# Scan stage: one scan instruction over three channel blocks for 9 of 16 states, with statistics, y and residuals moved in the order of VectorE

**Trace summary.** One profiled execution on the slowest core, in us unless ns is written; L12 is line 12 of the kernel. 1 busy time (PEld: TensorE's weight loads), 2 busy tenths in 40 slices (PEclk: granted clock), 3 DMA queues, 4 the chain that ended last, 5 costly groups with the idle time before them and its releaser, 6 DMA issues. The chain is left out here.

```text
span 9992.6 us, 127174 instructions
## 1 busy us (share of the span) xinstructions
PE 8306.1 (83%) x37557; PEld 5054.1 (51%) x37557; DVE 7459.1 (75%) x8825; ACT 4684.6 (47%) x9720; POOL 5005.5 (50%) x1965
## 2 busy tenths in 40 slices
PE   7999999996666664888888888888888888889999
PEld 4666666665554552444444444444444444456666
DVE  3555555555999997999999999998999999933333
ACT  1222222224555553555555555555555555534444
POOL 0000000003766664788788787887878878800000
PEclk9999999998888886999999999999989999989999
DMA  5656666563232322222222222222222222234444
GB/s 138 156 143 151 151 146 156 142 151 71 63 82 68 77 77 72 69 72 77 70 70 77 69 73 74 72 76 68 73 76 71 71 75 71 71 108 124 125 119 116
DMA packets 333310, 952.60 MB, mean 95 GB/s; under 512 B 69200, under 2 KB 201200, under 8 KB 310896
## 3 DMA queue, kind: packets, MB, share of 16 engines
q1 hardware_dynamic: 310576, 789.77, 30.9%
q0 software_dynamic: 11264, 77.21, 3.3%
q10 hardware_dynamic: 10752, 77.10, 2.3%
HBM read 778.67 MB, written 165.21 MB: 94 GB/s over the span
## 5 line engine op out<-in xcount | busy, mean ns | idle before, releaser
L1643 POOL TENSOR_TENSOR l_hc<-l_h,l_crep 128x1176 f32<-128x1176 f32 x1024 | 2737.7, 2681 | 896.9 <-DVE l_h L1682 443.3
L433 PE MATMUL l_psum_conv<-l_hi,l_toep 112*128 112x432 f16 (+8 forms) x9600 | 2587.3, 332 | 10.5 <-issue 8.2
L1470 PE MATMUL l_psum_y<-l_hc,l_ident 128*128 128x392 f32 x6168 | 2232.5, 504 | 121.6 <-DVE l_y L1688 119.3
L1682 DVE TENSOR_TENSOR_SCAN l_h<-l_decay,l_state,l_psum_dub 128x392 f32<-128x392 f32 x2016 | 1930.1, 1013 | 22.0
L1470 PEld LDWEIGHTS l_psum_y<-l_hc,l_ident 128*128 128x128 f32 x6168 | 1207.9, 198 | 1040.8 <-issue 274.5
L433 PE MATMUL l_psum_conv<-l_lo,l_toep 112*128 112x416 f16 (+5 forms) x4800 | 1591.6, 332 | 0.0
L912 POOL TENSOR_TENSOR l_acc<-l_acc,l_prod 96x1568 f32<-96x1568 f32 x224 | 1014.3, 4530 | 535.7 <-ACT l_prod L1028 520.2
L1555 ACT ACTIVATE l_decay<-l_delta,l_aneg 128x392 f32<-128x392 f32 x2313 | 1261.4, 610 | 3.2 <-POOL l_delta L1599 2.5
L433 PEld LDWEIGHTS l_psum_conv<-l_hi,l_toep 112*128 112x128 f16 x9600 | 947.6, 99 | 612.8 <-issue 17.4
L1665 DVE TENSOR_TENSOR l_psum_dub<-l_du,l_psum_b 128x1176 f32<-128x1176 f32 x768 | 1064.5, 1386 | 75.8 <-POOL l_du L1604 36.8
L389 POOL DMA_DIRECT2D l_x<-in_x x32 | 16.5, 516 | 1984.4 <-DVEq L648 1929.8
(11 more groups left out here) (227 smaller groups left out, 12468.1 us busy)
## 6 DMA issues: line engine op xcount, KB each, us to landing
l_toep<-taps_l SPq DMA_DIRECT2D x384, 645.8 KB
l_crep<-bc_seq SPq DMA_DIRECT2D x1028, 196.0 KB, 3.4
l_toep<-taps_l SPq DMA_DIRECT2D x384, 173.2 KB
l_brep<-bc_seq SPq DMA_DIRECT2D x514, 98.0 KB, 3.2
l_x<-x SPq DMA_DIRECT2D x132, 294.0 KB, 4.7
x<-l_xo SPq DMA_DIRECT2D x130, 294.0 KB, 3.5
l_x<-in_x POOLq DMA_DIRECT2D x32, 1176.0 KB, 8.4
x<-l_out ACTq DMA_DIRECT2D x32, 1176.0 KB, 8.7
```

The costliest lines, as they stand in the source:

```text
L433: last = mm(CV[j][:, i0 * B:(i0 + n) * B], rows_[:, r * PITCH:r * PITCH + OUT], img[:, p, i0 + d:i0 + d + n, c * B:(c + 1) * B], start=(d ...
L1470: last = mm(Yb[k][:, 0:TS], ident[:], hc[:, n % RING, k, :], start=(n == 0), stop=(n == NST - 1))
L1643: nc.gpsimd.tensor_tensor(hc[:, n % RING], h[:, n % 4], crep[:, q % CRING, n % CN, :].unsqueeze(1).to_broadcast([128, ND, TS]), ALU.mult). ...
L1682: v.tensor_tensor_scan(h[:, n % 4, k, :], decay[:, nth(n) % 4, k, :], Db[:, k, 0:TS], start, ALU.mult, ALU.add).then_inc(h_done, 1)
```

**Old kernel.**

| what | value |
|---|---|
| time, median of 3 runs | 9994.01 us (9993.47 to 10000.96) |
| the profiled execution | 9994.31 us, its span 9992.6 us |
| busy over the whole span | PE 83%, DVE 75%, ACT 47%, POOL 50% |
| granted TensorE clock, mean | 0.923 of full speed |
| scan, L1682 | 2016 of 392 columns with a carried state, 1013 ns each |
| scan of pooled states, L1680 | 672, 1013 ns each |
| product of B and du, L1665 | 768 of 1176 columns, 1386 ns each |
| product of h and C on GpSimd, L1643 | 1024, 2681 ns each |
| product of B and du on GpSimd, L1626 | 256, 2683 ns each |
| sum of the states on TensorE, L1470 | 6168 matmuls, 2232.5 us busy |

**Reference program.**

```
seq   = norm(x) as (image, pixel, channel)
proj  = seq @ W_proj.T + b_proj          # 192 x_in, 192 delta, 16 Bm, 16 Cm
delta = softplus(delta + dt_bias);  A = -exp(A_log)      # A: (192, 16)
def step(h, inp):                        # over the pixels, for 16 states n
    d_t, x_t, b_t, c_t = inp
    h = exp(d_t[..., None] * A) * h + (d_t * x_t)[..., None] * b_t[:, None, :]
    y_t = einsum('bdn,bn->bd', h, c_t)
    return (h, y_t)
out = (ys + x_in * D) @ W_out.T + b_out
```

**Patch.**

- For the states 0, 1, 2, 4, 5, 8, 9, 12 and 13 (`fused`) the three blocks of 393 columns lie in one row and are scanned by one instruction. Each block begins with a column whose decay is 0 and whose input is the kept state (in `du`, times a 1 that the spread of B has there), so the scan starts anew from it. The products of these states lie in a row that crosses the PSUM banks.
- ScalarE writes that first column (`first_column`) for all 12 states that aren't pooled, between their decays, and `drive` waits for it. The decays of state 3 wait for the whole scan of state 2.
- `statistics` is called before the scan of state 3 of the next step; `finish_y` before the scan of the fifth state (n = 4), and each residual after its scan instead of before it.
- TensorE: the fourth projection is issued at n = 4 instead of 5 (the others stay), and at n = 4 the spread stands before the sum. `hc` has 8 buffers instead of 4, `u` 2 instead of 4.
- ScalarE: the next step's `normalise` is called at n = 13 instead of at n = 0.

```diff
--- before.py
+++ after.py
...
+TE = TS + 1
...
-RING = 4
+RING = 8
...
-        decay = sb("decay", [128, 4, ND, TS])
-        h = sb("h", [128, 4, ND, TS])
+        decay = sb("decay", [128, 4, ND, TE])
+        h = sb("h", [128, 4, ND, TE])
+        zero = sb("zero", [128, ND])
...
-        Db = ctx.enter_context(nc.psum_tensor("l2_psum_dub", [128, ND, 512], F32))
+        dub = ctx.enter_context(nc.psum_tensor("l2_psum_dub", [128, ND * 512], F32))
+        row = dub[:, 0:ND * TE]
+        Db = dub[:].rearrange("p (k x) -> p k x", k=ND)
...
-        ISSUE = (1, 2, 3, 5, 6, 7, 9, 11, 13, 15)
+        ISSUE = (1, 2, 3, 4, 6, 7, 9, 11, 13, 15)
...
+        def fused(n):
+
+            return not pooled(n) and n not in (6, 10, 14)
...
-                mm(Bb[:, 0:TS], sel[:, n, :], bcs[:, j % 2, :], start=True, stop=True).then_inc(b_done, 1)
+                mm(Bb[:, 0:TE], sel[:, n, :], bcs[:, j % 2, :], start=True, stop=True).then_inc(b_done, 1)
...
+            pe.sem_inc(y_done, RING - BACKLOG)
...
+                        if n == BACKLOG:
+                            spread(i, j, n + 1)
                         add_state(i, *divmod(j * NST + n - BACKLOG, NST))
-                        if not pooled(n):
+                        if not pooled(n) and n != BACKLOG:
                             spread(i, *divmod(j * NST + n + 1 + pooled(n + 1), NST))
...
 
-                act.wait_ge(h_done, at(i, j, NST * ND, n * ND + 5 * ND))
-                a_(state[:, n, :], h[:, n % 4, :, TS - 1], ACT.Copy).then_inc(state_kept, 1)
-
-            def decays(i, j, n):
+                act.wait_ge(h_done, at(i, j, NST * ND, (n + 5) * ND))
+                a_(state[:, n, :], h[:, n % 4, :, TE - 1], ACT.Copy).then_inc(state_kept, 1)
+
+            def first_column(i, j, n):
+
+                act.wait_ge(dub_done, at(i, j, NV, nth(n) + 1))
+                if j % STEPS == 0:
+                    a_(du[:, j % 2, :, 0], zero[:], ACT.Copy).then_inc(first_set, 1)
+                else:
+                    act.wait_ge(state_kept, i * (STEPS * NST - 1) + ((j - 1) * NST + n + 1))
+                    a_(du[:, j % 2, :, 0], state[:, n, :], ACT.Copy).then_inc(first_set, 1)
+
+            def decays(i, j, n, k):
 
                 m = nth(n)
-                if n == 0:
+                if n == 0 and k == 0:
                     act.wait_ge(delta_du, at(i, j, 2, 1))
-                if not isinstance(i, int):
+                if k == 0 and not isinstance(i, int):
                     before, turn = state_of((m - 4) % NV), (m - 4) // NV
-                    act.wait_ge(h_done, at(i, j + turn, NST * ND, before * ND + 5 * ND))
-                for k in range(ND):
-                    a_(decay[:, m % 4, k, :], delta[:, j % 2, k, :], ACT.Exp, scale=aneg[:, k, n:n + 1]).then_inc(decay_done, 1)
+                    act.wait_ge(h_done, at(i, j + turn, NST * ND, (before + 5) * ND))
+                a_(decay[:, m % 4, k, 1:TE], delta[:, j % 2, k, :], ACT.Exp, scale=aneg[:, k, n:n + 1]).then_inc(decay_done, 1)
 
             def decay_psum(i, j, n, k):
 
-                act.wait_ge(h_done, at(i, j, NST * ND, (n - 1) * ND + k + 1 + 4 * ND))
+                act.wait_ge(h_done, at(i, j, NST * ND, (n + 4) * ND if fused(n - 1) else (n + 3) * ND + k + 1))
                 a_(Db[:, k, 0:TS], delta[:, j % 2, k, :], ACT.Exp, scale=aneg[:, k, n:n + 1]).then_inc(decayp_done, 1)
 
             act.wait_ge(consts, 16 * 9)
             a_(aneg[:], alog[:], ACT.Exp).then_inc(soft, 1)
-            act.wait_ge(ready, 7)
+            act.wait_ge(ready, 12)
             normalise(0, 0)
             for n in range(PREP):
                 keep(0, 0, n)
             softplus(0, 0)
             middle_part(0, 0)
+            normalise(0, 1)
             for n in range(ODD - 1):
-                decays(0, 0, n)
+                for k in range(ND):
+                    decays(0, 0, n, k)
+            first_column(0, 0, 0)
             with act.Fori(0, PAIRS) as i:
                 for j in range(STEPS):
                     for n in range(NST):
                         if n > 0 or j > 0:
                             keep_state(i, *divmod(j * NST + n - 1, NST))
                         if not pooled(n + 3):
-                            decays(i, *divmod(j * NST + n + 3, NST))
-                        if n == 0:
-                            normalise(i, j + 1)
+                            decays(i, *divmod(j * NST + n + 3, NST), 0)
+                            decays(i, *divmod(j * NST + n + 3, NST), 1)
+                        if not pooled(n + 1):
+                            first_column(i, *divmod(j * NST + n + 1, NST))
+                        if not pooled(n + 3):
+                            decays(i, *divmod(j * NST + n + 3, NST), 2)
                         if n == 4:
                             softplus(i, j + 1)
                         if n == 8:
                             middle_part(i, j + 1)
-                        if pooled(n + 1):
+                        if n == 13:
+                            normalise(i, j + 2)
+                        if pooled(n + 1) and not fused(n):
                             decay_psum(i, j, n + 1, 0)
                         if n + 1 in ISSUE[:PREP]:
                             keep(i, j + 1, ISSUE.index(n + 1))
                         if pooled(n + 1):
-                            decay_psum(i, j, n + 1, 1)
-                            decay_psum(i, j, n + 1, 2)
+                            for k in range(0 if fused(n) else 1, ND):
+                                decay_psum(i, j, n + 1, k)
 
...
                 if n == 0:
                     dve.wait_ge(delta_du, at(i, j, 2, 2))
                 dve.wait_ge(b_done, at(i, j, NV, nth(n) + 1))
-                dve.wait_ge(h_done, at(i, j, NST * ND, n * ND + 4 * ND))
-                v.tensor_tensor(Db[:, :, 0:TS], du[:, j % 2], Bb[:, 0:TS].unsqueeze(1).to_broadcast([128, ND, TS]), ALU.mult).then_inc(dub_done, 1)
+                dve.wait_ge(first_set, at(i, j, NV, nth(n) + 1))
+                dve.wait_ge(h_done, at(i, j, NST * ND, (n + 4) * ND))
+                v.tensor_tensor(row.rearrange("p (k x) -> p k x", k=ND) if fused(n) else Db[:, :, 0:TE], du[:, j % 2], Bb[:, 0:TE].unsqueeze(1).to_broadcast([128, ND, TE]), ALU.mult).then_inc(dub_done, 1)
 
             def scan(i, j, n):
-                dve.wait_ge(hc_done, at(i, j, NST, n + 1))
+                dve.wait_ge(hc_done, at(i, j, NST, n + 1 + RING - 4))
                 if j * NST + n >= 4:
                     dve.wait_ge(state_kept, i * (STEPS * NST - 1) + (j * NST + n - 3))
                 if pooled(n):
                     dve.wait_ge(dubp_done, at(i, j, NP, n // ODD + 3))
+                    for k in range(ND):
+                        start = 0.0 if j == 0 else state[:, n, k:k + 1]
+                        dve.wait_ge(decayp_done, at(i, j, NP * ND, n // ODD * ND + k + 1))
+                        v.tensor_tensor_scan(h[:, n % 4, k, 1:TE], Db[:, k, 0:TS], dubp[:, k, :], start, ALU.mult, ALU.add).then_inc(h_done, 1)
                 else:
                     dve.wait_ge(decay_done, at(i, j, NV * ND, nth(n) * ND + ND))
                     dve.wait_ge(dub_done, at(i, j, NV, nth(n) + 2))
-                for k in range(ND):
-                    start = 0.0 if j == 0 else state[:, n, k:k + 1]
-                    if pooled(n):
-                        dve.wait_ge(decayp_done, at(i, j, NP * ND, n // ODD * ND + k + 1))
-                        v.tensor_tensor_scan(h[:, n % 4, k, :], Db[:, k, 0:TS], dubp[:, k, :], start, ALU.mult, ALU.add).then_inc(h_done, 1)
+                    if fused(n):
+                        v.tensor_tensor_scan(h[:, n % 4].rearrange("p k x -> p (k x)"), decay[:, nth(n) % 4].rearrange("p k x -> p (k x)"), row,
+                                             0.0, ALU.mult, ALU.add).then_inc(h_done, ND)
                     else:
-                        v.tensor_tensor_scan(h[:, n % 4, k, :], decay[:, nth(n) % 4, k, :], Db[:, k, 0:TS], start, ALU.mult, ALU.add).then_inc(h_done, 1)
+                        for k in range(ND):
+                            start = 0.0 if j == 0 else state[:, n, k:k + 1]
+                            v.tensor_tensor_scan(h[:, n % 4, k, 1:TE], decay[:, nth(n) % 4, k, 1:TE], Db[:, k, 1:TE], start, ALU.mult, ALU.add).then_inc(h_done, 1)
 
             def finish_y(i, j):
 
                 dve.wait_ge(y_done, at(i, j + 1, NST, RING))
                 for k in range(ND):
-                    v.scalar_tensor_tensor(ys[:, k, :], u[:, j % 4, k, :], vec[:, k, 3:4], Yb[k][:, 0:TS], ALU.mult, ALU.add).then_inc(ys_done, 1)
+                    v.scalar_tensor_tensor(ys[:, k, :], u[:, j % 2, k, :], vec[:, k, 3:4], Yb[k][:, 0:TS], ALU.mult, ALU.add).then_inc(ys_done, 1)
 
...
+            v.memset(decay[:, :, :, 0], 0.0).then_inc(ready, 1)
...
+            v.memset(bcs[0:2 * BROWS // 2, :, 0], 1.0).then_inc(ready, 1)
...
                     for n in range(NST):
```

(76 more changed lines are left out.)

**Outcome.** The kernel now needs 3.5% less time.

The changed kernel takes 9639.71 us, median of 4 runs (9637.0 to 9643.01), against 9993.74 us, median of 4 (9987.1 to 10000.96): 354 us less, ratio 0.9646 with a 95% interval of 0.9629 to 0.9662. The profiled execution took 9643.01 us, its span 9641.3 us; the mean granted clock of TensorE rose from 0.923 to 0.936.

The account below looks back on a forecast made before the run. VectorE was taken to set the pace, busy 4361.94 of 4800 us in the scan stage. 5.4 + 2.0 - 1.0 = 6.4 us a step, times 64 = 410 us, gave 9584 us, between 9500 and 9730.

Parts of the forecast that it names:

- my own low case: Whole sum: the long scan saves nothing and new waits cost 3 us a step, leaving a gain of 154 us.
- The waits for the sum and for the output projection would go, 5.4 us a step: VectorE before `finish_y` and the residuals: the sum's 228.7 us and most of 116.2 us go, 3.6 + 1.8 us a step.
- Nine long scans would save 2.0 us a step: VectorE's scans: nine triples of 2.87 us become single scans of about 2.65 us, 0.22 us saved each.
- New waits would cost 1 us a step: Waits that come back, from TensorE waiting longer for y at the fifth state: 1 us a step lost.
- The chain I named: TensorE waits for y, may run slow behind it, and delays the projection ScalarE keeps ahead of state 7's decays.
- The scans of state 3 might wait by the same chain: State 3 was said to have the same chain as state 7; no size of its own, 1 us a step for new waits.
- The first columns might hold up the products: ScalarE's copy before each product delays VectorE 0.65 us at 12 products, scans save nothing: about 10148 us; slower 0.03.
- the forecast's three terms: Per step: 5.4 us of VectorE's waits gone, 2.0 us saved by long scans, 1.0 us lost to new waits.

**Why the prediction was right, and which term was off.**

I forecast 9584 us, a gain of 410 us, within 9500 to 9730 us; the kernel took 9639.71 us, a gain of 354 us. The sign and the range held, and the sum was 56 us too hopeful. The range's upper end stood on no sum: my own low case, a gain of 154 us, gives 9840 us and lies outside it.

The main cause of the gain is where the statistics stand. They need nothing new and take 2.7 us. At the end of a step they stood ahead of the product that TensorE's next matmul needs: TensorE idled 3.53 us, its next six matmuls then took 4.15 us (granted clock 0.50, which is 1.2 GHz) in place of 2.14 (1.00, which is 2.4 GHz), and three states later VectorE waited 3.68 us for the last step's sum:

```profile
6089.31 1.69 DVE L1688 SCALAR_TENSOR_TENSOR l_y<-l_u,l_vec,l_psum_y 128x392 f32<-128x392 f32 x3 [3.68 <-PE l_psum_y L1470]
```

Called in front of the scan of state 3 the statistics fill that very wait, and TensorE runs its matmuls without the slow stretch. With this move alone the kernel before took 9714.82 us in place of 9993.27, 278 us less. With this move alone taken back, the changed kernel took 9828.74 us, 189 us more, as VectorE then waited 273.1 us for decays in place of 93.3.

The Trainium skill, TensorE: Matmul & The Clock Gate, section "HAM oscillation — how this bites in real kernels", describes a kernel whose matmuls wait between short bursts and start at the half clock after each wait. The traces here agree for this gap: 4.15 us for six matmuls after an idle 3.53 us, 2.14 us where the gap is gone.

Point by point:

- **The waits for the sum and for the output projection would go, 5.4 us a step.** Right in size: 228.7 and 116.2 us became 4.9 and 7.0 us, 333 us or 5.2 us a step. The cause was named only in part, though, and so the size owes something to luck: I gave part of it to y at the fifth state and to the residuals behind their scans, and the statistics alone took 282 us of these waits. With `finish_y` back at state 3 the time was 9631.17 us, no more than with it at the fifth state. And with the long scans in the old order, residuals before their scans, the wait for the output projection was already down from 116.2 to 26.3 us.
- **Nine long scans would save 2.0 us a step.** A bit too much. One takes 2.609 us where I estimated 2.65, and three took 2.87: 0.26 us saved. But 0.11 us pass between a product and a long scan in place of 0.03 to 0.04, so a pair comes every 4.14 us in place of 4.33, 0.19 us saved, 1.7 us a step or 109 us in all. With the scans split again 87 us came back; 14 us of the rest are shorter waits for decays in that kernel.
- **New waits would cost 1 us a step.** This is the term that was furthest off: VectorE waits 93.3 us, 1.46 us a step, for the decays of pooled states. The chain I named was there (TensorE idles, runs slow, the projection is kept late by ScalarE, and the decays behind it are late), but I named only the later y as its start. The spread for state 5, now ahead of the sum, is enough for it: it holds TensorE until the product of state 4 is done, and twelve matmuls behind it take 5.88 us in place of 4.11. With y back at state 3 and the spread still ahead, TensorE idled 4.89 us and VectorE still waited 85.6 us for decays; with the spread behind the sum as well, the idle time before the pooled scans was 0.0 us and the kernel took 9544.31 us, 87 us less. The later y with the spread behind the sum was not run, so the later y isn't cleared: in the changed kernel TensorE is out of other work at 6081.25 - 3.09 = 6078.16 us, and the sum, which y holds up, starts at 6082.94, so it would idle some 4.8 us for y alone, an estimate. A wait for y does slow TensorE: in the kernel before with only the statistics moved, where the spread stands behind the sum, it idled 2.84 us for y and then ran at a granted clock of 0.50, though VectorE's pooled scans hardly waited there (2.4 us in all). TensorE in that kernel:

```profile
6042.99 4.26 PE L1470 MATMUL l_psum_y<-l_hc,l_ident 128*128 128x392 f32 x6 [2.84 <-DVE l_y L1688]
```

- **The scans of state 3 might wait by the same chain.** They did not in the changed kernel: the first projection runs at 2.14 us for six matmuls. They did, by 3.55 us in a step, once the statistics were moved back.
- **The first columns might hold up the products.** They did not: one wait of 39.2 us at the start of the stage, 36.8 us before for another operand.

By the forecast's three terms, 346 us of waits gone, 128 us of scans and 64 us of new waits were 333, 109 and 93 us: 349 us, so that the terms missed by 13, 19 and 29 us, all towards a smaller gain.

Counted by VectorE's groups: 223.8 + 109.2 us of waits gone, 132.7 us less of scans, 35.2 us more of gaps ahead of the scans that aren't pooled, 93.4 us more ahead of the pooled ones, is 337 us. The other 17 of the 354 us I can't name a group for. From the first scan to the last the time fell by 364 us, from 4744 to 4380, and the first scan stands 12 us later than before.

The parts don't add up, as each changes what TensorE's idle gaps are. The statistics alone give 278 us, and all but VectorE's three moves (the long scans with their layout, and the new order of ScalarE and TensorE) 128 us, 406 together; the whole change, with its new wait, gives 354. The residuals' move was not tried by itself.

**What to carry to other kernels.**

Work that waits for nothing, such as statistics, belongs where the engine would otherwise wait, and not where it leaves a second engine without input: where the second engine runs slow behind the gap, as it did here, the loss is paid twice. Before putting one matmul ahead of another in TensorE's order, ask which of them can start first; one that waits for a late product holds back all that stands behind it. Compare means over all steps, not one step: 6.85 us of the step shown against 5.7 us in the mean.

**What the runs showed of the hardware.**

- Three scans of 392 columns cost 2.87 us, one of 1179 columns 2.609. From 1.013 and 2.609 us for one instruction, a column takes (2609 - 1013) / 787 = 2.03 ns and some 0.22 us are fixed. Three follow each other every 0.93 us, and 392 columns are 0.80 of it, so 0.13 us of the fixed part stay for each instruction more and some 0.08 us overlap with the one before. The Trainium skill, VectorE: DVE Perf Modes, section "The TRN2 errata — SBUF-src ops pay a fixed extra latency per instruction", says that one large tile pays the fixed cost once and many small ones pay it each. That agrees here in kind, with 0.26 us saved by two instructions less.
- TensorE's slow stretches don't follow from the length of the last gap alone. After 2.41 us idle, six matmuls took 2.14 us in the kernel with the statistics alone moved (granted clock 1.00); in the kernel before, after the same 2.41 us, they took 3.75 (0.54):

```profile
6062.46 0.46 PE L1463 MATMUL l_psum_b<-l_bcs,l_sel 128*128 128x392 bf16 x1 [2.41 <-DVE l_psum_dub L1665]
6062.71 3.75 PE L1454 MATMUL l_psum_p<-l_y,l_wo 128*128 128x392 f32 x6
```

- GpSimd's product of h and C fell from 2681 to 2478 ns, though its arithmetic is the same. The groups of the changed kernel, of that with the scans split again, and of the kernel before with the statistics alone moved:

```profile
L1671 POOL TENSOR_TENSOR l_hc<-l_h,l_crep 128x1176 f32<-128x1176 f32 x1024 | 2533.9, 2478 | 795.7 <-DVE l_h L1710 480.4 <-DVE l_h L1705 204.7 <-DVE l_h L1715 98.8
L1654 POOL TENSOR_TENSOR l_dub_pool<-l_du,l_brep 128x1176 f32<-128x1176 f32 x256 | 633.3, 2474 | 0.0
...
L1627 POOL TENSOR_TENSOR l_delta<-l_delta,l_e 128x1176 f32<-128x1176 f32 x65 | 174.5, 2684 | 0.1
```

```profile
L1671 POOL TENSOR_TENSOR l_hc<-l_h,l_crep 128x1176 f32<-128x1176 f32 x1024 | 2532.6, 2476 | 882.1 <-DVE l_h L1715 675.1 <-DVE l_h L1705 206.0 <-POOL l_bcs L1644 0.6
```

```profile
L1643 POOL TENSOR_TENSOR l_hc<-l_h,l_crep 128x1176 f32<-128x1176 f32 x1024 | 2738.2, 2685 | 608.7 <-DVE l_h L1680 343.7 <-DVE l_h L1682 253.4 <-POOL l_bcs L1616 9.7
```

It is short in the kernels with the new layout, with the long scans or without, and long with the old one; the sum of `delta` and `e`, whose tiles are as before, stays at 2684 ns. So it goes with the tiles' layout: h is read from column 1 of rows of 393, and `hc` has 8 buffers. The buffers are not needed for it: GpSimd's product of B and `du`, which reads `du` from column 1 of rows of 393 and doesn't touch `hc`, fell from 2683 to 2474 ns as well. Nor does writing such rows shorten anything: the product of `delta` and `u`, which writes `du` and reads rows of 392, takes 2681 ns. Whether the row length or the start column does it was not tried. VectorE's long waits are for TensorE before the change and for ScalarE after it, and GpSimd itself waits 795.7 us, nearly all of it for the scans, so the shorter product is off the path.
